# Larger chunks and shared sums in the edge stage, pixels on partitions in the gate stage, another softplus in the input stage

### What is the reference?

```
# layer 1
lap = [[0, -1, 0], [-1, 4, -1], [0, -1, 0]]          # per channel, zero padding
y = merge_w @ (x + lap * x) + merge_b                # 192 x 192, 1x1

# layer 2, after the two scans over all pixels
x_bi = 0.5 * (x_fwd + x_bwd)
h = sigmoid(Wr @ x) * x_bi
mu, var = mean(h, over the 192 channels), var(h, over the 192 channels)
out = Wo @ ((h - mu) * rsqrt(var + 1e-5) * ln_g + ln_b)

# layer 3, before its scan (d_inner 384, rank 12, 16 states)
x_in, z = split(W_in @ x)
x_conv = silu(depthwise_conv4(x_in) + conv_b)
dt, B_ssm, C_ssm = split(W_x @ x_conv)
delta = softplus(W_dt @ dt + b_dt + b_dt)
```

### Which lines change?

In the edge stage a chunk has 768 pixels. VectorE builds the sum of the four neighbours from one sum of shifted rows (U, shared by two directions) and a second sum of shifted U; GpSimd only clears the border. The residual goes through TensorE as a product with the identity, ScalarE adds the bias and issues the stores, and VectorE is left with the sums and the statistics. In the gate stage the projection leaves pixels on partitions, the scan's result is turned by TensorE to the same layout, the layer norm takes bn_stats and bn_aggr on VectorE, and the normalised values are turned back, where ScalarE applies gain and offset. In the input stage softplus takes u = 1 + e and the logarithm of u, and its correction is built from u's rounding error; two of VectorE's six passes over the 1536 columns of a chunk are gone. Each stage touched ends with semaphores set back as before. The diff shows the core. In its first two parts the lines taken out are left out, since they stand in the kernel above.

```diff
@@ edges_and_merge
+    RC = 8
     NP = RC * W
     NCH = H // RC
+    N = B * NCH
     WP = W + 2
+    RX, RO = 6, 4
     with Phase(nc, "ed") as p:
         GN = p.sb([HC, 4, 2])
+        group_norm_terms(nc, k, k.ST, 24, GN)
+        XI = p.sb([HC, RX, 2, NP])
+        XP = p.sb([HC, H + 2, 2, WP])
+        U = p.sb([HC, 2, RC + 1, 2, W + 1])
+        S = p.sb([HC, 2, RC, 2, W])
+        XO = p.sb([HC, RO, 2, NP])
         WM = p.sb([HC, 2, C])
         BM = p.sb([HC, 2])
+        PE = [p.ps([HC, 4, 512]) for _ in range(2)]
...
+                def affine(c):
+                    b, r = c // NCH, c % NCH
+                    e.wait_ge(s_xi[c % RX], 16 * (c // RX + 1))
                     if b:
+                        e.wait_ge(s_e, c - NCH + 2)
+                    for h in range(2):
+                        ins = e.activation(XP[:, 1 + r * RC:1 + (r + 1) * RC, h, 1:1 + W],
+                                           XI[:, c % RX, h, :].rearrange("p (y x) -> p y x", x=W),
+                                           ACT.Identity, bias=GN[:, 2 * b + h, 1:2], scale=GN[:, 2 * b + h, 0:1])
+                    ins.then_inc(s_xn, 1)
+                def put(c):
+                    q = c % RO
+                    e.wait_ge(s_pe, c + 1)
+                    if c >= RO:
+                        e.wait_ge(s_st[q], 16 * (c // RO))
+                        e.wait_ge(s_bn, c - RO + 1)
+                    for m in range(2):
+                        ins = e.activation(XO[:, q, m, :].rearrange("p (j n) -> p j n", j=2),
+                                           PE[c % 2][:, 2 * m:2 * m + 2, 0:NP // 2], ACT.Identity, bias=BM[:, m:m + 1])
+                    ins.then_inc(s_xo, 1)
+                def store(c):
+                    b, r, q = c // NCH, c % NCH, c % RO
+                    e.wait_ge(s_xo, c + 1)
+                    e.dma_start(k.d["x2"][b, :, :, r * NP:(r + 1) * NP].rearrange("h p n -> p h n"), XO[:, q, :, :])\
+                        .then_inc(s_st[q], 16)
...
+            @blk.tensor
+            def _(e):
+                e.wait_ge(s_w, 32)
+                for c in range(N):
                     q = c % 2
+                    e.wait_ge(s_xi[c % RX], 16 * (c // RX + 1))
+                    e.wait_ge(s_e, c + 1)
                     if c >= 2:
+                        e.wait_ge(s_xo, c - 1)
                     for m in range(2):
+                        for j in range(2):
+                            part = slice(j * (NP // 2), (j + 1) * (NP // 2))
+                            out = PE[q][:, 2 * m + j, 0:NP // 2]
+                            e.matmul(out, k.ident[0:HC, 0:HC], XI[:, c % RX, m, part], start=True, stop=False)
+                            for h in range(2):
+                                ins = e.matmul(out, WM[:, h, m * HC:(m + 1) * HC], S[:, q, j * (RC // 2):(j + 1) * (RC // 2), h, :],
+                                               start=False, stop=(h == 1))
                     ins.then_inc(s_pe, 1)
             @blk.vector
             def _(e):
+                def corner(c):
+                    r = c % NCH
+                    y = r * RC + 1
+                    e.wait_ge(s_xn, c + 1 if r == NCH - 1 else c + 2)
+                    e.tensor_tensor(lines(U[:, c % 2]), lines(XP[:, y - 1:y + RC, :, 1:W + 2]), lines(XP[:, y:y + RC + 1, :, 0:W + 1]),
+                                    ALU.add).then_inc(s_u, 1)
+                def around(c):
+                    e.wait_ge(s_u, c + 1)
                     if c >= 2:
+                        e.wait_ge(s_pe, c - 1)
+                    e.tensor_tensor(lines(S[:, c % 2]), lines(U[:, c % 2, 0:RC, :, 0:W]), lines(U[:, c % 2, 1:RC + 1, :, 1:W + 1]),
+                                    ALU.add).then_inc(s_s, 1)
+                def edge(c):
+                    y = c % NCH * RC + 1
+                    e.wait_ge(s_s, c + 1)
+                    e.scalar_tensor_tensor(out=lines(S[:, c % 2]), in0=lines(XP[:, y:y + RC, :, 1:W + 1]), scalar=5.0,
+                                           in1=lines(S[:, c % 2]), op0=ALU.mult, op1=ALU.subtract).then_inc(s_e, 1)
+                def statistics(c):
+                    b, r = c // NCH, c % NCH
+                    e.wait_ge(s_xo, c + 1)
                     for m in range(2):
+                        for j in range(2):
+                            ins = e.bn_stats(k.ST[:, 2 * b + m, 2 * r + j, :],
+                                             XO[:, c % RO, m, j * (NP // 2):(j + 1) * (NP // 2)])
+                    ins.then_inc(s_bn, 1)
+                e.wait_ge(s_z, 4)
+                for c in range(N + 3):
+                    if c < N:
+                        corner(c)
+                    if 1 <= c <= N:
+                        edge(c - 1)
+                    if c < N:
+                        around(c)
+                    if c >= 3:
+                        statistics(c - 3)
```

```diff
@@ gate_and_project
+        SG = p.sb([128, R2, NBK, C])
+        HH = p.sb([128, 3, NBK, C])
+        HS = p.sb([128, R2, NBK, 6])
+        MV = p.sb([128, 3, NBK, 2])
+        RS = p.sb([128, 3, NBK])
+        HN = p.sb([128, R2, NBK, C])
+        HT = p.sb([HC, R2, 2, T])
         XO = p.sb([HC, R2, 2, T])
         WR = p.sb([HC, 2, C])
         WO = p.sb([HC, 2, C])
         GB = p.sb([HC, 2, 2])
+        EP = p.sb([128, 1])
+        PR = p.ps([128, NBK, 256])
+        PY = p.ps([128, NBK, 256])
+        PH = p.ps([HC, 2, T])
         PO = p.ps([HC, 2, T])
...
+                    e.activation(SG[:, n % R2, :, :], PR[:, :, 0:C], ACT.Sigmoid).then_inc(s_sg, 1)
+                def affine(n):
+                    e.wait_ge(s_ht, n + 1)
                     if n >= R2:
+                        e.wait_ge(s_po, n - R2 + 1)
+                    for h in range(2):
+                        ins = e.activation(HT[:, n % R2, h, :], PH[:, h, :], ACT.Identity,
+                                           bias=GB[:, h, 1:2], scale=GB[:, h, 0:1])
+                    ins.then_inc(s_af, 1)
                 def spread(n):
+                    e.wait_ge(s_mv, n + 1)
                     if n >= 3:
                         e.wait_ge(s_hn, n - 2)
+                    e.activation(RS[:, n % 3, :], MV[:, n % 3, :, 1], ACT.Ln, bias=EP[:, 0:1]).then_inc(s_ln, 1)
                     e.wait_ge(s_ln, n + 1)
                     e.activation(RS[:, n % 3, :], RS[:, n % 3, :], ACT.Exp, scale=-0.5).then_inc(s_rs, 1)
+                e.wait_ge(s_w, 48)
                 e.wait_ge(s_ep, 1)
                 norm(0)
+                for i in range(N + 2):
                     if i + 1 < N:
                         norm(i + 1)
                     if i < N:
                         sigmoid(i)
+                    if 2 <= i:
+                        affine(i - 2)
                     if 1 <= i <= N:
                         e.preload_act_table_set("natural_log_exp_and_others")
+                        spread(i - 1)
...
+                e.wait_ge(s_w, 48)
+                for i in range(N + 3):
                     if i < N:
                         e.wait_ge(s_xn, i + 1)
                         if i >= 1:
                             e.wait_ge(s_sg, i)
+                        for u in range(NBK):
+                            for h in range(2):
+                                ins = e.matmul(PR[:, u, 0:C], XN[:, i % R2, h, u * 128:(u + 1) * 128], WR[:, h, :],
+                                               start=(h == 0), stop=(h == 1))
+                        ins.then_inc(s_r, 1)
+                        e.wait_ge(s_s, i + 1)
+                        if i >= 1:
+                            e.wait_ge(s_h, i)
+                        for u in range(NBK):
+                            for h in range(2):
+                                ins = e.transpose(PY[:, u, h * HC:(h + 1) * HC], YF[:, i % RY, h, u * 128:(u + 1) * 128],
+                                                  k.ident[0:HC, 0:HC])
+                        ins.then_inc(s_yt, 1)
+                    if 2 <= i < N + 2:
+                        n = i - 2
+                        e.wait_ge(s_hn, n + 1)
+                        if n >= 1:
+                            e.wait_ge(s_af, n)
+                        for u in range(NBK):
+                            for h in range(2):
+                                ins = e.transpose(PH[:, h, u * 128:(u + 1) * 128], HN[:, n % R2, u, h * HC:(h + 1) * HC],
+                                                  k.ident[:, :])
+                        ins.then_inc(s_ht, 1)
+                    if 3 <= i:
+                        n = i - 3
                         e.wait_ge(s_af, n + 1)
                         if n >= 1:
                             e.wait_ge(s_xo, n)
+                        for m in range(2):
+                            for h in range(2):
+                                ins = e.matmul(PO[:, m, :], WO[:, h, m * HC:(m + 1) * HC], HT[:, n % R2, h, :],
+                                               start=(h == 0), stop=(h == 1))
```

(158 more changed lines are left out.)

101 lines of the change are left out of this document (4 added, 97 removed).

### What does the profiler show before the change?

One profiled execution on the slowest core, in us unless ns is written; L12 is line 12 of the kernel. 1 busy time (PEld: TensorE's weight loads), 2 busy tenths in 40 slices (PEclk: granted clock), 3 DMA queues, 4 the chain that ended last, 5 costly groups with the idle time before them and its releaser, 6 DMA issues. The chain is left out here.

```text
span 13664.2 us, 237197 instructions
## 1 busy us (share of the span) xinstructions
PE 12753.0 (93%) x80318; PEld 10364.2 (76%) x80318; DVE 11814.1 (86%) x15792; ACT 11116.3 (81%) x13034; POOL 7173.1 (52%) x3803
## 2 busy tenths in 40 slices
PE   7899999999999999999999999866098989999999
PEld 4799999999999999999999999322033345555555
DVE  4699999999999999999999999579867978888888
ACT  2688888888888888888888888219676878998898
POOL 0255555555555555555555555143320058888887
PEclk9999999999999999999999999578598889999999
DMA  4677767667777766767776666734443433333332
GB/s 124 161 178 179 178 178 177 177 177 178 178 179 178 177 177 177 179 177 178 179 177 177 178 177 169 187 82 165 132 133 119 151 116 106 103 105 99 105 103 85
DMA packets 826538, 2102.27 MB, mean 154 GB/s; under 512 B 83476, under 2 KB 440266, under 8 KB 681802
## 3 DMA queue, kind: packets, MB, share of 16 engines
q1 hardware_dynamic: 760994, 2046.19, 56.4%
q10 hardware_dynamic: 64359, 40.89, 1.1%
HBM read 1818.10 MB, written 268.74 MB: 153 GB/s over the span
## 5 line engine op out<-in xcount | busy, mean ns | idle before, releaser
L513 PE MATMUL dc_p<-dc_t 96*128 96x144 f32 x51948 | 6846.2, 285 | 25.8 <-PEq L510 25.8
L579 POOL TENSOR_TENSOR dc_t<-dc_t 128x648 f32<-128x648 f32 x2885 | 4526.3, 1569 | 4016.6 <-POOLq L578 3970.1
L513 PEld LDWEIGHTS dc_p<-dc_t 96*128 96x128 f32 x51948 | 6529.7, 189 | 47.0 <-issue 26.3
L639 DVE TENSOR_TENSOR dc_t<-dc_p,dc_t 128x1296 f32<-128x1296 f32 x2886 | 4343.7, 1505 | 507.3 <-DVEq L637 444.6
L458 ACT ACTIVATE dc_t<-dc_t 96x1152 f32<-96x1152 f32 x2892 | 3590.2, 1241 | 464.0 <-ACTq L482 457.4
L460 ACT ACTIVATE dc_t<-dc_t 96x1152 f32<-96x1152 f32 x2892 | 3367.7, 1164 | 347.2 <-ACTq L459 10.1
L2072 DVE TENSOR_TENSOR_SCAN ms_t<-ms_t,ms_p 128x512 f32<-128x512 f32 x1728 | 2128.4, 1271 | 283.3 <-PE ms_p L2014 203.5
L1988 POOL TENSOR_TENSOR ms_t<-ms_t 128x1536 f32<-128x1536 f32 x576 | 1987.9, 3456 | 503.3 <-DVE ms_t L2072 499.5
L2024 PE MATMUL ms_p<-ms_t,top_t 128*128 128x512 f32 x3456 | 1774.7, 596 | 0.0
L553 PE MATMUL dc_p<-dc_t 128*128 128x180 f32 (+1 forms) x7488 | 1633.6, 318 | 14.7 <-PEq L548 8.7
L2014 PEld LDWEIGHTS ms_p<-top_t,ms_t 128*128 128x128 f32 x6912 | 848.7, 141 | 968.6 <-issue 692.1
(11 more groups left out here) (209 smaller groups left out, 9823.8 us busy)
## 6 DMA issues: line engine op xcount, KB each, us to landing
dc_t<-sxd SPq DMA_DIRECT2D x1446, 864.0 KB, 5.7
ms_t<-bcd SPq DMA_DIRECT2D x576, 256.0 KB, 3.3
dc_t<-xrT SPq DMA_DIRECT2D x145, 675.0 KB, 8.3
kvd<-wk_t SPq DMA_DIRECT2D x18, 1536.0 KB, 5.1
xvd<-mi_t SPq DMA_DIRECT2D x36, 768.0 KB, 3.5
szd<-mi_t SPq DMA_DIRECT2D x36, 768.0 KB, 5.7
dld<-mi_t SPq DMA_DIRECT2D x36, 768.0 KB, 3.4
ms_t<-dld SPq DMA_DIRECT2D x36, 768.0 KB, 6.8
```

The costliest lines, as they stand in the source:

```text
L513: ins = e.matmul(PT[j % 2][:, t // 3, (t % 3) * 144:(t % 3 + 1) * 144], HX[:, m // 2 % RP, m % 2, t * 128:(t + 1) * 128], XW[:, i, ky:ky + ...
L579: e.tensor_tensor(z[:, :, 0:HALF], z[:, :, 0:HALF], z[:, :, HALF:2 * HALF], ALU.add)\
L639: e.tensor_tensor(Zt[:, n % 4, :].rearrange("p (b m i) -> p b m i", b=3, i=CG), PT[n % 2][:, :, 0:432].rearrange("p b (m i) -> p b m i", i ...
```

### How fast was the old version?

| what | value |
|---|---|
| median of 3 runs | 13669.76 us (13667.76 to 13674.38) |
| profiled execution, its own time | 13666.01 us |
| its span | 13664.2 us |
| busy PE / DVE / ACT / POOL, share of the span | 93% / 86% / 81% / 52% |
| edge stage, first to last instruction | 8821 to 9142 us |
| gate stage | 9868 to 10286 us |
| input stage | 10302 to 11012 us |
| turn of 128 x 128 in the scan stage (L2014), busy per instruction | 1047.1 us / 6912 = 151 ns |
| edge stage, DVE L1022, one with 384 columns, shortest / median | 544 / 554 ns |
| gate stage, DVE L1540, one with 1024 columns | 1222 ns |
| input stage, DVE L1798 / L1804, one with 1536 columns | 948 / 1759 ns |
| gate stage, ACT L1433 (square) / L1439 and L1441 (spread), one | 1057 / 683 and 630 ns |
| input stage, ACT L1707 / L1709, three of each in a chunk, together | 1.84 / 1.85 us |

### What happened to the run time?

Faster: a run takes 1.7% less time than it did.

The changed kernel takes 13440.49 us (13436.58 to 13443.53, 4 runs), the kernel before 13669.28 us (13667.76 to 13674.38, 4 runs beside them): 228.8 us less by the medians, a ratio of 0.9832 with a 95% interval of [0.9815, 0.9849]. The spans of the two profiled executions are 13664.2 and 13440.4 us, 223.8 us apart.

A forecast was written before the change was run, and what follows sets the result against it. Each stage has its own limit: VectorE and TensorE nearly level in the edge stage, TensorE in the gate stage, TensorE and the relu/abs chain in the input stage. -96, -77 and -18 sum to -191: 13480 us, range 13400 to 13570.

The forecast's parts named there:

- -96 us for the edge stage: Edge stage: 321 us become about 225, with 8.1 us a chunk and 30 us of start and end.
- -77 for the gate stage: Gate stage: TensorE is the limit; a chunk goes from 11.3 to 9.2 us, 2.1 us saved in each of 36.
- -18 for the input stage: Input stage: TensorE and the chain to the next projection hold the chunk near 18.1 us, so only 0.5 x 36.
- the four averages' 8 passes: Gate stage: these TensorE passes, at 443 ns each before, go; 24 passes a chunk took 11.3 us.
- the 16 turns: Gate stage: TensorE gains 16 turns a chunk at 0.15 us, 2.4 us in all.
- The 0.6 us added for waits: Gate stage: TensorE's work was summed to 8.6 us a chunk, but the chunk was put at 9.2 us.
- 2.1 x 36: Gate stage: 2.1 us saved in each of 36 chunks and nothing else, stated as -77 us.
- a chunk of 8.1 us: Edge stage: new chunk of 768 pixels, 24 times; VectorE needs 7.7 us and TensorE about 7.7 at full clock.
- a possible 110: Input stage: the -110 us set aside for -18; VectorE loses 0.95 + 1.76 us and 0.4 of waits a chunk.
- Its three terms (10.6, 3.3 and 5.3): Input stage: us that TensorE runs in turn in each chunk without a gap, 5.3 at about half clock.
- The danger that was named: Edge and gate stage: TensorE stays at half clock, 15.4 and 17 us a chunk, +70 and +200, 13930 us; slower: chance 0.02.

### Why was the prediction right, and which terms were off?

The forecast was 13480 us with a range of 13400 to 13570, as the sum of -96 us for the edge stage, -77 for the gate stage and -18 for the input stage. Measured were 13440.49 us, 228.8 less than before, and -107, -98 and -15 by stage. The main cause of the gain is that two stages lost work on the engine that limited them. In the edge stage this was VectorE, slowed by GpSimd (107 us). In the gate stage it was TensorE (98 us). Together they make 205 of the 224 us between the two traces.

**Gate stage: the cause was right, the chunk was sized too long.** The forecast said that TensorE is the limit, that the four averages' 8 passes go, and that a chunk shrinks from 11.3 to 9.2 us. (A pass is one of the two instructions as which a float32 matmul shows.) The limit is shown: with the output product done twice, which gives back just 8 passes, the stage went from 336.8 to 447.4 us, above its 434.7 before, and the kernel to 13553.7 us. With the new gate stage alone in the kernel before, the kernel took 13568.72 us, against 13673.86 beside it, and the stage 338.1 us.

The terms that missed are the two chunks. The chunk before was 10.67 us ((10253.5 - 9880.1) / 35 between the first and last sigmoid); the forecast had divided the whole stage, with its start and end, by 36. By starts in the timeline, 24 passes at 0.43 us filled 10.3 of the 10.67. The chunk is 7.91 us now ((10045.4 - 9768.4) / 35), and not 9.2. TensorE's timeline of a chunk without a wait, changed kernel (start, us):

```profile
9909.51 3.60 PE L1519 MATMUL gp_p<-gp_t 96*96 96x512 f32 x8
9912.95 2.76 PE L1491 MATMUL gp_p<-gp_t 96*128 96x192 f32 x16
9915.55 0.82 PE L1499 MATMUL gp_p<-top_t,gp_t 96*128 96x96 f32 x8
9916.21 1.04 PE L1509 MATMUL gp_p<-top_t,gp_t 128*96 128x128 f32 x8
9917.08 3.17 PE L1519 MATMUL gp_p<-gp_t 96*96 96x512 f32 x7
```

From start to start, 8 passes of 512 columns take 3.44 us, 16 of 192 columns 2.60, and the two groups of turns 0.66 and 0.87: 7.57 us. The largest part of the miss is the 16 turns, priced at 0.15 us of busy time each, 2.4 us, where they take 1.53. The 0.6 us added for waits were 0.34, and the passes, priced at 443 ns for 512 columns, take 430. (10.67 - 7.91) x 36 is 99 us, and 98 were measured. The forecast's own 2.1 x 36 is 76 us, not the 77 that it states.

**Edge stage: the cause was right, the gain a little larger.** The forecast had a chunk of 8.1 us, with TensorE and VectorE nearly level. It is 7.74 us: TensorE's 24 passes at full clock without a gap, with VectorE's list at 7.15 us. That is 9 of the 11 us by which the gain was larger than forecast. What the 107 us are made of was measured in part. Without GpSimd's sums the old stage took 291.8 instead of 334.4 us, 43 less, since VectorE's sum of 384 columns fell from 1126 to 543 ns. With bias and residual put back on VectorE the new stage took 245.7 instead of 227.2 us, so their move to TensorE and ScalarE is worth 18. Two more parts are read from the traces and no run isolates them. The new stage doesn't have the pause of 19.7 us in which VectorE waited for the second image. And its first product starts 16.8 us after its first load, not 26.9: in the kernel before, ScalarE started at 8837.7 us, right behind GpSimd's clearing of the whole padded image (16.1 us, to 8837.5), where now four pieces of at most 0.52 us are cleared. This makes about 91 us. The last 16, shared sums and fewer, larger instructions among them, weren't taken apart, and the parts need not add exactly.

**Input stage: the size was right, but the gain lies elsewhere than forecast.** Two of VectorE's six softplus passes went, 2.7 us of a chunk of 18.6 by their durations, and the forecast gave only 18 us of a possible 110, as TensorE's projections, rank product and 44-output product already filled the chunk. Its three terms (10.6, 3.3 and 5.3) make 19.2 us, more than the 18.1 that it took for the new chunk: they are those of the longer chunk, about one in three. And it spread the gain evenly, 0.5 us over each of 36 chunks. The traces show none in the first half: the first 18 steps from chunk to chunk have the same lengths, 17.66 or 19.27 us, before and after, 18.2 on average. VectorE took 18.56 us a chunk before (10599.46 to 10618.02 us between its first softplus pass in two chunks) and fell behind TensorE. TensorE had no gap in the first half and was busy for 306 of 320 us in the second, where VectorE set the pace: the last 17 steps took 315.6 us, 18.56 each. These steps now take 302.6 us, 13 of the 15 us gained.

In the chunks of 17.66 us that remain, two limits stand at nearly one height: the 44-output product at about half clock (4.4 us) and relu and abs on ScalarE (3.7 us and a signal), after which the next projection may start. With two thirds of relu left out the stage stayed at 706.3 us (707.3 in the changed kernel); with two thirds of the product left out it rose to 792.1 us, as the granted clock fell to 0.50 in the next passes.

**The danger that was named did not come.** The forecast put the kernel at 13930 us if TensorE stayed at half clock in the edge and gate stages (with its 15.4 us a chunk the edge stage would add 79 us, not the 70 that it states). The granted clock is 1.00 in the middle of both, with TensorE busy for 160 of 160 and 243 of 260 us.

### What carries over to other kernels?

Price a change in each stage by that stage's own limit, and by starts in the timeline, not by busy time or by the stage's length over its number of chunks. Then ask what limits next: here the second limit stood close below the first, by 2% in the input stage (17.28 against 17.66 us) and by 8% in the edge stage (7.15 against 7.74 us).

Work taken from an engine that is hardly ever idle can be worth almost nothing when the engine beside it has no gap at all: 2.7 us less of VectorE's work in each of 36 chunks brought 15 us. So compare the rhythm of both engines before pricing the cut.

Where VectorE is the limit and reads its operands from SBUF, count what elementwise work on GpSimd costs VectorE: here it was 43 us of a stage of 334.

### What did the hardware show that was not expected?

**Fewer passes, slower kernel.** With 4 of 36 passes a chunk left out of the input stage, two thirds of its 44-output product, the changed kernel took 13523.25 us, 83 more. TensorE then stood idle for 2.3 us a chunk, and the granted clock was 0.50 (1.2 GHz) in the 5.2 us that followed. The clock had already fallen to a mean of 0.56 in the product ahead of the gap, so how much of this is due to the gap is not shown.

**The clock also fell while TensorE had no gap.** The changed kernel's input stage, the 12-row product and the two halves of the 44-output product behind it (us, then busy time of PE, PEld, DVE, ACT and POOL, PEclk, DMA share, GB/s):

```profile
10412.40:10415.20 2.80, 2.80 (x8) 1.05 (x7) 0.88 (x2) 2.57 (x2) 0.00 (x0) 1.00 0.33 125
10415.20:10417.20 2.00, 2.00 (x5) 0.54 (x5) 1.85 (x4) 1.98 (x5) 0.00 (x0) 0.67 0.02 4
10417.20:10419.50 2.30, 2.30 (x4) 0.30 (x2) 2.15 (x5) 2.10 (x5) 0.00 (x0) 0.55 0.00 0
```

TensorE is busy in all of it, and yet the mean clock falls from 1.00 to 0.67 and 0.55, between its full and its half level. What it ran before the fall was the product that contracts only 12 rows. That is not shown to be the cause: in four chunks near the end of the stage the clock did not fall behind that product, and the 44-output product took 2.77 us instead of 4.47; relu and abs then held the chunk at 17.28 us (10683.78 to 10701.06 between two rank products). The Trainium skill ("TensorE: Matmul & The Clock Gate", "What's actually happening") says that the array's clock has a low and a full state and that recent activity lifts it to the full one; the two levels agree with the runs here, and the rows above show a fall without idle time.

**GpSimd also slows VectorE's tensor_scalar.** In the edge stage of the kernel before, VectorE's sum of 384 columns took 1126 ns beside GpSimd and 543 without it. In the new gate stage the four normalizing instructions take up to two and a half times as long when GpSimd adds the two scans at that moment. VectorE's timeline of the changed kernel:

```profile
9905.43 3.11 DVE L1546 TENSOR_SCALAR gp_t<-gp_t 128x192 f32<-128x192 f32 x4
...
9914.29 1.62 DVE L1546 TENSOR_SCALAR gp_t<-gp_t 128x192 f32<-128x192 f32 x4
...
9921.86 1.24 DVE L1546 TENSOR_SCALAR gp_t<-gp_t 128x192 f32<-128x192 f32 x4
```

GpSimd of the same stretch:

```profile
9905.13 2.42 POOL L1527 TENSOR_TENSOR gp_t<-gp_t 96x1024 f32<-96x1024 f32 x1 [6.60 <-DMA gp_t<-ybd]
9912.56 2.36 POOL L1527 TENSOR_TENSOR gp_t<-gp_t 96x1024 f32<-96x1024 f32 x1 [5.00 <-DMA gp_t<-ybd]
9923.52 2.36 POOL L1527 TENSOR_TENSOR gp_t<-gp_t 96x1024 f32<-96x1024 f32 x1 [8.60 <-DMA gp_t<-ybd]
```

The third group ends at 9923.10 us, before GpSimd's next addition starts, and takes 1.24 us. The second begins 0.63 us before GpSimd is done (9914.92) and takes 1.62; the first begins 2.12 us before GpSimd is done (9907.55) and takes 3.11, and TensorE then waits 1.09 us for the turn back. The Trainium skill ("SBUF — State Buffer", "SBUF: two separate sides") says that VectorE and GpSimd share one pair of ports under an exclusive lock. By the same section of the Trainium skill, VectorE needs the pair for its modes that use two ports, and also for two inputs from SBUF while GpSimd reads SBUF. The edge stage agrees (1126 against 543 ns for a sum of two SBUF operands), and so does the tensor_scalar here; VectorE's product of the gate, which reads one operand from PSUM, ran at nearly one length throughout (L1561, 929 to 959 ns).
